# Adaptive-gated LoRA layers folded into one: the source layout of the first weight portions, and the place of a small split

**Profile.** The page is one execution under the profiler, slowest core; times in us unless marked ns, Lnnn a source line. Parts: engine busy times, 40 slices in busy tenths (PEclk is TensorE's granted clock), DMA queues, the critical chain, the costliest instruction groups (busy, mean ns, idle before and its releaser), DMA issues.

```text
span 76.2 us, 1060 instructions
## 1 busy us (share of the span) xinstructions
PE 69.9 (92%) x374; PEld 59.9 (79%) x374; DVE 43.3 (57%) x121; ACT 33.0 (43%) x75; POOL 11.6 (15%) x15
## 2 busy tenths in 40 slices
PE   5999999999999999999999999999999999999200
PEld 2378999999989999888888888888888888888000
DVE  0055659729999668999203093091864534539860
ACT  6337379379994031340003228908337034290400
POOL 4000000000000000000006009406024033140630
PEclk9999999999999999999999999999999999999998
DMA  0989999999991000000000000003051210301504
GB/s 10 290 234 301 352 414 419 443 387 374 400 349 42 0 0 0 4 9 0 0 0 0 0 0 0 0 0 138 4 216 59 111 35 0 124 14 71 204 0 138
DMA packets 4229, 9.80 MB, mean 129 GB/s; under 512 B 384, under 2 KB 1152, under 8 KB 3968
## 3 DMA queue, kind: packets, MB, share of 16 engines
q1 hardware_dynamic: 4224, 9.73, 34.9%
HBM read 7.63 MB, written 2.10 MB: 128 GB/s over the span
## 4 chain that ended last, share of the span: by engine, by line
PE 77%; DMA 6%; issue 5%; POOLq 2%; POOL 2%; DVE 2%; SPq 1%; ACT 1%; DVEq 1%
PE ps L544 31%; PE ps L473 14%; PE ps L573 9%; PE ps L523 8%; PE ps L481 7%; DMA fold_f<-w_fold 6%; PE ps L587 4%; PE ps L526 3%; POOLq L75 2%; POOL x_out L229 2%; PE ps L538 1%; DVE z_b L406 1%; ACT fold L235 1%; DVE x_out L417 1%; SPq L195 1%
## 5 line engine op out<-in xcount | busy, mean ns | idle before, releaser
L544 PE MATMUL ps<-M,x 128*128 128x512 f32 x96 | 23.3, 391 | 0.0
L544 PEld LDWEIGHTS ps<-M,x 128*128 128x128 f32 x96 | 17.9, 188 | 3.7
L229 POOL TENSOR_TENSOR x_out<-x_out,z_b 128x512 f32<-128x512 f32 x8 | 10.8, 1354 | 60.9 <-DVE z_b L406 60.9
L268 ACT ACTIVATE fold_f<-z_b 128x512 f32<-128x512 f32 x7 | 4.4, 633 | 18.1 <-DVE z_b L406 18.0
L473 PE MATMUL ps<-fold 128*128 128x384 f32 x60 | 11.0, 336 | 0.2 <-ACT fold L235 0.2
L331 DVE TENSOR_TENSOR fold<-fold_f,fold 128x384 fp32r<-128x384 f32 (+1 forms) x12 | 6.8, 601 | 6.9 <-ACT fold L235 6.9
L473 PEld LDWEIGHTS ps<-fold 128*128 128x128 f32 x60 | 10.3, 188 | 0.4 <-ACT fold L235 0.4
L481 PE MATMUL ps<-fold 128*128 128x256 f32 x60 | 8.4, 289 | 0.0
L481 PEld LDWEIGHTS ps<-fold 128*128 128x128 f32 x60 | 7.8, 191 | 0.7 <-DVE fold L331 0.3
L235 ACT ACTIVATE fold<-fold_f 128x384 fp32r<-128x384 f32 (+1 forms) x12 | 6.2, 554 | 4.8 <-DMA fold_f<-w_fold 4.6
L406 DVE TENSOR_TENSOR z_b<-ps,bias_b 128x512 f32<-128x512 f32 x8 | 5.4, 685 | 4.9 <-PE ps L544 4.9
(11 more groups left out here) (55 smaller groups left out, 65.2 us busy)
## 6 DMA issues: line engine op xcount, KB each, us to landing
x_f<-x SPq DMA_DIRECT2D x2, 1024.0 KB, 10.5
x_out<-x_tok SPq DMA_DIRECT2D x2, 1024.0 KB, 15.4
out<-x_out SPq DMA_DIRECT2D x7, 256.0 KB, 2.0
fold_f<-w_fold SPq DMA_DIRECT2D x2, 640.0 KB, 6.9
fold_f<-w_fold SPq DMA_DIRECT2D x4, 192.0 KB, 4.3
fold_f<-w_fold SPq DMA_DIRECT2D x2, 256.0 KB, 3.7
route_f<-route_in SPq DMA_DIRECT2D x1, 288.0 KB, 7.7
B_f<-ffn_B SPq DMA_DIRECT2D x1, 256.0 KB, 11.5
```

Source lines behind the costliest of these rows:

```text
L229: pool.tensor_tensor(x_out[:, t, :], x_out[:, t, :], z_b[:, t % 3, :], ALU.add).then_inc(xz_done, 1)
L544: return pe.matmul(ps[:, Z_BANKS[t % 3], :], lhs, M[:, k, j, 0:O], start=(k == 0 and (i, j) == PRODUCTS[0]), stop=(k == KC and (i, j) == P ...
```

**Starting point.**

| what | value |
|---|---|
| time, median of 3 runs | 78.47 us (78.32 to 78.49) |
| time of the profiled execution | 78.02 us |
| its span in the profile | 76.2 us |
| TensorE (PE) busy | 69.9 us, 92% of the span |
| VectorE (DVE) busy | 43.3 us, 57% |
| ScalarE (ACT) busy | 33.0 us, 43% |
| portions of 192 KB, issue to landing | 4.3 us (median of 4) |
| portions of 256 KB, issue to landing | 3.7 us (median of 2) |
| whole chunks of 640 KB, issue to landing | 6.9 us (median of 2) |
| chain that ended last | PE 77%, DMA 6%, issue 5% |

**Computes.**

```python
logits = x @ Wr.T + 5.0 * one_hot(language)
gates  = softmax of the top two logits, 0 elsewhere
y = x @ W.T + 2.0 * einsum('bter,bte,eor->bto', einsum('btd,erd->bter', x, A), gates, B)
z = y @ V.T + b
m = einsum('ebsr,ero,e->bso', einsum('bsd,edr->ebsr', y, C), G, p)
gamma = minimum(0.5 * norm(z) / (norm(m) + 1e-6), 1.0)
out = x + z + gamma * m
```

**Patch.** Before, a portion's 128 rows are cut out of the rows of 5,120 bytes of a chunk. After, the host stores the three portions of chunks 0 and 1 one behind the other, each as a contiguous block, so that the rows of a portion (1,536 or 2,048 bytes) adjoin; chunks 2 and 3 are laid out as before. Sizes, order and destination of the loads are unchanged. Apart from that, ScalarE makes p * B and its high part behind M's high parts instead of ahead of them, and VectorE makes its low part behind M's low parts.

```diff
+            def piece(k, cols):
+                return w_fold[k, P * cols.start:P * cols.stop].rearrange("(p c) -> p c", p=P)
+
             for k in range(2):
-                sp.dma_start(fold_f[:, k, C_OUT0_INB], w_fold[k][:, C_OUT0_INB]).then_inc(out0_inB_in[k], 16)
-                sp.dma_start(fold_f[:, k, C_OUT], w_fold[k][:, C_OUT]).then_inc(out_in[k], 16)
-                sp.dma_start(fold_f[:, k, C_IN_A], w_fold[k][:, C_IN_A]).then_inc(inA_in[k], 16)
+                sp.dma_start(fold_f[:, k, C_OUT0_INB], piece(k, C_OUT0_INB)).then_inc(out0_inB_in[k], 16)
+                sp.dma_start(fold_f[:, k, C_OUT], piece(k, C_OUT)).then_inc(out_in[k], 16)
+                sp.dma_start(fold_f[:, k, C_IN_A], piece(k, C_IN_A)).then_inc(inA_in[k], 16)
             for k in range(2, KC):
-                sp.dma_start(fold_f[:, k, :], w_fold[k]).then_inc(fold_in[k], 16)
+                sp.dma_start(fold_f[:, k, :], piece(k, slice(0, 2 * W))).then_inc(fold_in[k], 16)
...
             split_hi(x1[:, HI], x1_f[:], x1_in)
+            for bank in range(FOLD_BANKS):
+                M_high(bank)
             act.wait_ge(B_in, 16)
             act.activation(pB_f[:], B_f[:], ACT.Copy, scale=route_f[:, P_AT:P_AT + 1]).then_inc(pB_done, 1)
             act.wait_ge(pB_done, 1)
             act.activation(pB[:, HI, :], pB_f[:], ACT.Copy).then_inc(hi_done, 1)
-            for bank in range(FOLD_BANKS):
-                M_high(bank)
...
             split_lo("x1", x1[:, LO], x1_f[:], x1[:, HI])
-            split_lo("B", pB[:, LO, :], pB_f[:], pB[:, HI, :])
             for bank in range(FOLD_BANKS):
                 M_low(bank)
+            split_lo("B", pB[:, LO, :], pB_f[:], pB[:, HI, :])
```

More of the change, by code:

```diff
@@ L648 @@
     w_in = np.concatenate([V.T, C.transpose(1, 0, 2).reshape(O, E * R)], axis=1)
-    w_fold = np.concatenate([w_out[:, :P], w_in[:, 384:], w_out[:, P:], w_in[:, :384]], axis=1).reshape(KC, P, -1)
+    pieces = [np.concatenate([w_out[:, :P], w_in[:, 384:]], axis=1), w_out[:, P:], w_in[:, :384]]
+    w_rows = np.concatenate(pieces, axis=1)
+    w_fold = np.stack([np.concatenate([c[k * P:(k + 1) * P].reshape(-1) for c in (pieces if k < 2 else [w_rows])])
+                       for k in range(KC)])
     a_route = np.concatenate([A.reshape(E * R, D).T, Wr.T], axis=1).reshape(KC, P, -1).transpose(1, 0, 2).reshape(P, -1)
```

**Outcome.** Run time stayed within half a per cent, down by 0.46%.

| | before | after |
|---|---|---|
| median | 78.38 us (77.48 to 78.77, 22 runs) | 77.83 us (77.19 to 78.18, 22 runs) |
| time of the profiled execution | 78.02 us | 78.09 us |
| its span | 76.2 us | 76.3 us |
| ratio, 95% interval | | 0.9954 [0.9935, 0.9974] |

The change makes the kernel 0.46% faster, 0.36 us by the ratio. The two profiled executions do not show it: the one of before is among the quicker of its kernel, the one of after among the slower of its own, and by them alone after is 0.1 us longer. So they are read here for what ends which wait, and the sizes are taken from the timed runs.

What follows compares the result with a forecast made beforehand. TensorE was held by the weights' arrival in chunk 0, then itself the limit to 65.5 us. Of at most 0.9 us of waits, 0.3 to 0.4 would return: 78.47 less about 0.35 gives 78.1 us, between 77.5 and 78.55.

Steps and rivals of the forecast that it cites:

- the earlier landing of the weights: Early loading, chunk 0: portions expected some 0.4 us sooner, 0.3 to 0.4 of at most 0.9 us of waits recovered.
- That the layout brings 0.3 to 0.4 us: Chunk 0: adjoining rows cost the DMA engines less per byte, so 0.3 to 0.4 us of TensorE's waits come back.
- 259 GB/s in the early stretch with 401 in the later one: Weight loading: at about the same DMA share, early portions of cut-out rows were said to cost more per byte.
- 0.63 us of the first 15 matmuls' 2.58: Chunk 0's start: 0.63 us lost, as the same 15 matmuls take 1.95 in chunk 1.
- That the order alone is worth almost nothing: Fold's end: p * B's low part delays M's by 0.68 us, but TensorE has only just ended the fold at 22.64.
- The forecast's 0.15 us of waiting ahead of the inA matmuls: Chunk 0: TensorE waits about 0.15 us behind inA 0, which lets ScalarE start only at 5.94.
- That the order has a use together with the first part: Fold's end: with a fold 0.3 sooner, bank 0's low part would be late; the move readies it up to 0.68 sooner.
- that ScalarE and VectorE have room behind for p * B: Behind M's parts: both engines have room for p * B before the sums of h.

**Why the time was right and the reason wrong.**

The main cause of the gain is the order on VectorE, not the layout. Before the change the low part of p * B, 0.68 us of VectorE, stood between x1's low part and M's first low part, and the first routing matmul (the first one behind the fold) waited for the latter. With the order alone changed the kernel took 77.84 us beside 78.26, ratio 0.9943 [0.9912, 0.9975]; with the layout alone changed it took 78.28, ratio 1.0015 [0.9985, 1.0046]. The whole change gave 0.9954 [0.9935, 0.9974].

The forecast time, 78.1 us or 0.37 less than before, fits the 0.36 by ratio, but its sum had one term, the earlier landing of the weights at 0.3 to 0.4 us, and that term is not found in the measured time. That the number fits is luck: another part of the change, put at almost nothing, brought about as much. Point by point:

**That the layout brings 0.3 to 0.4 us: not found in the time.** The argument compared 259 GB/s in the early stretch with 401 in the later one and put the difference down to rows cut out of longer rows. With contiguous portions the first 5.8 us of loading (1.9 to 7.7 us) moved 268 to 304 GB/s in four traces, with the old layout 276 to 318 in four others: no step between them. Nor did the portions land 0.4 us sooner over the eight traces: the median of the 192 KB ones, from issue to landing, is 3.4 to 4.7 us with contiguous portions and 3.5 to 4.3 without, and ScalarE started on the inA portion of chunk 0 at 4.85, 5.16, 5.49 and 6.09 us with them, at 5.02, 5.12, 5.34 and 5.94 without. So no run shows the cut rows to be why the early stretch moves less; why it does stays open. The Trainium skill ("DMA: Bandwidth & Descriptors", section "Why a DMA increments its semaphore by 16 and not by 1") has one descriptor move one contiguous run of the last dimension. The traces agree that adjoining rows were not joined: both kernels have 4,229 packets with the same 1,152 under 2 KB.

With the order in place, old and new layout gave 0.9943 and 0.9937, and with M's first low parts also made ahead of x1's, 0.9945 and 0.9934. So the contiguous portions may be worth 0.0006 to 0.0011; at intervals of about 0.003 either way on each ratio this is not resolved. The traces suggest what becomes of the forecast 0.3 to 0.4 us. The sum took 0.63 us of the first 15 matmuls' 2.58 for waiting, and every execution for alike. But in the first trace of the changed kernel these 15 took 2.60, so that nothing came back there. And in four of eight traces the matmuls themselves are slow for longer, about 440 ns each instead of 290 between 4.7 and 5.7 us, and TensorE hardly waits for a portion: there the fold ended at 22.87 and 23.00 us with contiguous portions and at 22.76 and 23.10 without. In the other four it ended at 22.07 and 22.17 with them, at 22.56 and 22.65 without. Even that half is lost where M's first low part is the limit, as it was in all three traces with p * B in front. That the layout gains some tenths in the quick executions, once the order is right, stays open; the timed runs do not hint at it, since with M's first low parts made ahead of x1's the fastest of twelve took 77.28 us with the old layout and 77.21 with the contiguous one.

**That the order alone is worth almost nothing, since TensorE has only just ended the fold: the step that failed.** Two limits stood close together, and the wrong one was taken to be last. The fold's last group ended at 22.56 us by the trace and the routing matmul started at 22.64; this was read as 0.08 us of slack. But the end of a matmul in the trace is modelled, and no release: inside the fold, where TensorE waits for nothing, the next group starts 0.16 us *ahead* of the modelled end of the group before it, so TensorE was free at 22.40 and waited 0.24. The Trainium skill ("Perfetto Trace Analysis", section "Tensor Engine Instruction (MATMUL, LD_WEIGHTS)") says that TensorE's end time is estimated while its start is recorded; the overlap of 0.16 us where nothing is waited for agrees. The forecast's 0.15 us of waiting ahead of the inA matmuls was read off a modelled end too; they start at 6.51 behind a group that ends at 6.36 (3.78 + 2.58), so that by the same overlap the wait was 0.31.

What held the routing matmul shows from the other side. In every trace where M's first low part comes late, the matmul starts 0.69 to 0.70 us after the start of that low part: 22.64 after 21.95 and 23.21 after 22.51 in the two executions of the kernel before, 22.84 after 22.14 with the layout alone, 22.78 after 22.08 and 22.04 after 21.35 in the two of the changed kernel. Where it comes early, the distance is larger (1.47 with the order alone) and the fold sets the start. The weight load ahead of that matmul had shown its idle time all along, 0.26 us, put down to "issue"; nothing else in the fold has such a gap after the first portions. The row of the kernel before:

```profile
22.61 0.19 PEld L523 LDWEIGHTS ps<-route,x 128*128 128x128 f32 x1 [0.26 <-issue]
```

**How far the order reaches.** x0 and x1 are the two halves of the tokens. M's first low part stands at the end of a chain that starts with the landing of x1: ScalarE's copy of it (1.92 us), its low part (2.29), then p * B. From the start of that copy to M's first low part the traces show 4.76 to 4.77 us with p * B in front (17.18 to 21.95 and 17.74 to 22.51 in the kernel before, 17.38 to 22.14 with the layout alone) and 4.16 to 4.17 with p * B moved (16.97 to 21.13 with the order alone, 17.91 to 22.08 and 17.18 to 21.35 in the changed kernel): 0.6 us saved on this chain. The gain in time is only what the chain exceeds the fold by, at most these 0.6: 0.24 and 0.27 in the two traces of before. An estimate for all eight traces, from the fold's end less 0.16 in each and from x1's copy plus 4.77 or 4.17 and the 0.70 to the matmul, gives a gain of 0 to 0.60 us, 0.29 in the mean. The measured 0.45 us (interval 0.20 to 0.69) includes this; whether the mean wait over the timed runs is larger than in the profiled ones is not shown. All of it passes to the end: from the first routing matmul to the end of the span it is 53.4 to 53.6 us in all eight traces.

**That the order has a use together with the first part, and that ScalarE and VectorE have room behind for p * B: held.** In the first trace of the changed kernel an early fold (22.07) met a late x1, and M's first low part then cost a wait even without p * B in front. Behind M's parts p * B delayed nothing that the time to the end shows. That VectorE's half of the move matters and not ScalarE's was not run by itself; it is read from M's first high part, which starts at 20.28 in the kernel before, 1.67 ahead of M's first low part:

```profile
20.28 3.38 ACT L253 ACTIVATE M<-ps 128x384 fp32r<-128x384 f32 x10
```

**What to carry to other kernels.**

Where a matmul starts just behind another engine's work and just behind its own, do not read slack from TensorE's modelled end: compare with a place where one group follows another without a wait, and look for a constant distance to the other engine's instruction over several executions. Work that is needed late (here p * B, first used at about 45 us) belongs behind the operand that the next matmul needs, even where one profile shows hardly a gap. And measure the parts of a two-part change each for itself before believing in the one that seems the larger: here the total fitted the wrong half.

**What the runs showed of the hardware.**

- TensorE went over to its quick pace at a different moment in each of the eight executions, whatever the kernel. In the stretch from 4.7 to 5.7 us a matmul of the fold takes 289 to 302 ns in four traces and 435 to 444 in the four others, and from 3.6 to 6.0 us a weight load takes 189 to 204 ns or 311 to 326; from 9.2 us on a weight load of the fold takes 188 to 190 in all eight. The engine had done the same work before in all, matmuls on constants from 0.77 us on. The traces' own entry of the granted clock at 1.00, its upper level (2.4 GHz), begins at 3.55 to 4.32 us in the first four and at 6.01 to 6.68 in the others, which is where the pace changes. The Trainium skill ("TensorE: Matmul & The Clock Gate", section "Part 1: The HAM clock gate (the "warmup" mystery)") has TensorE begin at 1.2 GHz and change to 2.4 at a point that varies from start to start; the traces agree, with the change at 3.55 to 6.68 us. The views of a profile print 1.00 ahead of that entry as well, as in this stretch of the second profile of the kernel before, where the entry begins only at 6.68 us, so that there the pace of the matmuls tells more than the clock column. The row (window, length, busy time of the five engines, clock, DMA share, GB/s):

```profile
4.50:5.50 1.00, 1.00 (x6) 1.00 (x6) 0.67 (x1) 0.15 (x1) 0.00 (x0) 1.00 0.83 258
```

- The landing of x0 and x1 varies between executions: ScalarE's copy of x0 started between 14.42 and 15.39 us and that of x1 between 16.97 and 17.91 in eight traces, with no order by layout.
- A source whose rows adjoin was not loaded faster than one whose rows of 1,536 and 2,048 bytes are cut out of 5,120-byte rows: 268 to 304 GB/s beside 276 to 318 in the first 5.8 us of loading.
